# Attention's first weights, rope and output weights loaded during the first feed-forward stage; first unit projected in two forms

**Trace summary.** The page is one execution under the profiler, slowest core; times in us unless marked ns, Lnnn a source line. Parts: engine busy times, 40 slices in busy tenths (PEclk is TensorE's granted clock), DMA queues, the critical chain, the costliest instruction groups (busy, mean ns, idle before and its releaser), DMA issues. The chain is left out here.

```text
span 526.1 us, 7104 instructions; the slowest of 8 cores (521.2 to 526.1 us)
## 1 busy us (share of the span) xinstructions
PE 467.4 (89%) x2191; PEld 303.1 (58%) x2191; DVE 367.3 (70%) x616; ACT 286.8 (55%) x467; POOL 264.1 (50%) x193
## 2 busy tenths in 40 slices
PE   1979999999999378699999999999999928799995
PEld 1857788888886265344444444444445416588883
DVE  4587987777776638879788878787851364378663
ACT  3684666666654434255555655555443225867772
POOL 1348766666664311338475656656371201456653
PEclk9997999999999669589999999999999965999998
DMA  6208356765440621220212212111010017097610
GB/s 170 63 15 196 108 151 182 170 166 154 128 110 1 182 55 40 50 51 20 52 44 49 56 35 61 31 51 41 22 22 0 22 29 219 10 208 241 162 47 21
DMA packets 31077, 45.17 MB, mean 86 GB/s; under 512 B 9344, under 2 KB 20608, under 8 KB 30912
## 3 DMA queue, kind: packets, MB, share of 16 engines
q1 hardware_dynamic: 31040, 44.72, 33.1%
HBM read 37.70 MB, written 0.68 MB: 73 GB/s over the span
## 5 line engine op out<-in xcount | busy, mean ns | idle before, releaser
L274 POOL TENSOR_TENSOR ffn_h_lo<-ffn_h,ffn_h_hi 128x512 fp32r<-128x512 f32 x62 | 80.1, 1293 | 63.1 <-ACT ffn_h_hi L330 63.1
L906 ACT ACTIVATE attn_p<-attn_st 128x1024 f32<-128x1024 f32 x64 | 65.5, 1023 | 56.6 <-PE attn_st L1180 55.1
L1006 DVE TENSOR_REDUCE attn_mx<-attn_max 128x2 f32<-128x1024 f32 x60 | 73.1, 1219 | 32.7 <-PE attn_max L1148 32.7
L498 PE MATMUL ffn_bank<-ffn_x_hi,ffn_w_hi 128*128 128x512 f32 x192 | 77.6, 404 | 0.0
L499 PE MATMUL ffn_bank<-ffn_x_hi,w_lo 128*128 128x512 f32 x192 | 77.5, 403 | 0.0
L500 PE MATMUL ffn_bank<-ffn_x_lo,ffn_w_hi 128*128 128x512 f32 x192 | 76.3, 397 | 0.0
L415 DVE TENSOR_TENSOR ffn_sgc<-ffn_bank,ffn_cw_wide 128x512 f32<-128x512 f32 x72 | 49.7, 690 | 32.6 <-ACT ffn_bank L357 32.0
L330 ACT ACTIVATE ffn_h_hi<-ffn_h 128x512 fp32r<-128x512 f32 x96 | 60.0, 625 | 17.1 <-DVE ffn_h L418 11.9
L357 ACT ACTIVATE ffn_bank<-ffn_bank 128x512 f32<-128x512 f32 x72 | 41.9, 582 | 50.0 <-PE ffn_bank L500 49.8
L1190 PE MATMUL attn_o_ps<-attn_p,attn_vp 128*64 128x512 f32 x256 | 69.0, 618 | 0.1
L828 POOL TENSOR_TENSOR attn_acc_p<-attn_acc_p,attn_p 128x1024 f32<-128x1024 f32 x22 | 58.3, 2649 | 11.1 <-ACT attn_p L906 10.7
(11 more groups left out here) (193 smaller groups left out, 859.4 us busy)
## 6 DMA issues: line engine op xcount, KB each, us to landing
ffn_cw_wide<-routing SPq DMA_DIRECT2D x72, 256.0 KB, 4.1
ffn_raw<-in_w_pairs SPq DMA_DIRECT2D x64, 192.0 KB, 6.9
attn_t<-attn_t SPq DMA_DIRECT2D x96, 64.0 KB, 2.0
attn_rden<-softmax_sums SPq DMA_DIRECT2D x14, 128.0 KB, 3.3
attn_w_raw<-in_w_kq SPq DMA_DIRECT2D x8, 128.0 KB, 2.6
attn_rope<-in_rope SPq DMA_DIRECT2D x1, 1024.0 KB, 7.1
x_sb<-in_x SPq DMA_DIRECT2D x2, 256.0 KB, 3.6
attn_p<-in_w_v SPq DMA_DIRECT2D x1, 512.0 KB, 4.7
```

What stands on the lines that cost most here:

```text
L274: nc.gpsimd.tensor_tensor(h_lo[:, i % H_RING, :], h[:, i % H_RING, :], h_hi[:, i % H_RING, :].bitcast(F32), ALU.subtract).then_inc(lo_done, 1)
L498: nc.tensor.matmul(out, hi, mov_hi, start=first, stop=False, **kw)
L906: nc.scalar.activation(p[:, g % RING, :, :], st[:], ACT.Exp, scale=HD ** -0.5).then_inc(exp_done, 1)
L1006: nc.vector.tensor_reduce(mx[:, qt, :, kh], max_out(U, n)[:], AX.X, ALU.max).then_inc(max_read, 1)
```

**Old kernel.**

- time before, median of 3 runs: 528.04 us (526.82 to 528.38)
- the profiled execution: its time, its span on the slowest core (core 0): 527.88 us, 526.1 us
- spans of the 8 cores: 521.2 to 526.1 us
- busy share of the span: TensorE, VectorE, ScalarE, GpSimd: 89%, 70%, 55%, 50%
- last update of x in the first feed-forward stage ends: 173.16 us
- first attention instructions: 173.45 us
- DMA traffic from 158 to 171 us; from 172 to 187 us: 1 GB/s; 163 GB/s
- first half of the turned input copied by ScalarE (x_hi): 180.10 us, for 0.58 us
- main score product of step 0 starts: 221.65 us

**Task.**

```python
x = x + 0.5 * ffn(layernorm(x))        # 64 experts, 8 of them chosen per token, and a shared one
q, k, v = heads(layernorm(x) @ qkv_w + qkv_b)
q, k = rope(q), rope(k)                # r0 = t0*cos - t1*sin; r1 = t1*cos + t0*sin
attn = softmax(q @ k.T / sqrt(64))
x = x + (attn @ v) @ out_w + out_b
x = x + 0.5 * ffn(layernorm(x))
```

**Patch.** Attention's rope table, value weights, output weights and first query and key weights are loaded by the first feed-forward stage's DMA queue, behind its own loads, into an arena that both stages use. One semaphore, for all five loads, lets attention begin with them.

The first unit's items are projected twice, with the weights as they are and with weights whose columns are exchanged, and VectorE rotates them straight out of PSUM; the DMAs and GpSimd take no part in this unit. The step list begins at g = -9. Four of the 16 groups of value products come ahead of it and twelve between the maxima; all of them are copied out by ScalarE, from two banks in place of three. The value bias's product with the output weights, and its additions, move from before the steps to steps 1 and 2.

```diff
-        kept_sg, kept_up = sb("kept_sg", [P, loose, BANK]), sb("kept_up", [P, loose, BANK])
+        kept_sg, kept_up = arena[:, 0:loose, :], arena[:, loose:2 * loose, :]
...
+            if early_loads is not None:
+
+                sp.wait_ge(h_done, weighted(loose - 1))
+                early_loads(sp)
...
-SPLIT_HIGH_AT, SPLIT_LOW_AT, LOAD_AT = -23, -22, -30
+SPLIT_HIGH_AT, SPLIT_LOW_AT, LOAD_AT = -23, -22, -25
 RECIPS = QT
-FIRST, LAST = ITEM_AT[0], KB * (UNITS - 2) + NORM_AT + 1
-
-V_GROUPS, V_BANKS = 2 * KB, 3
-V_FROM, V_STEP = -13, 4
+FIRST, LAST = PAIRS_FROM, KB * (UNITS - 2) + NORM_AT + 1
+
+V_GROUPS, V_BANKS = 2 * KB, 2
+V_AT = {-9: 1, -8: 1, -7: 2, -6: 1, -5: 2, -4: 2, -3: 2, -2: 1}
+V_BEFORE = V_GROUPS - sum(V_AT.values())
 DIMS = HEADS * HD
 
 OUT_FROM, EARLY_OUT = KB * (UNITS - 1), UNITS - 2
-BIAS_AT = V_FROM
+BIAS_AT = 1
+EXCHANGED = UNITS
...
+ARENA = {"rope": (0, 4), "wo": (4, 6), "p": (6, 14), "t": (14, 18), "acc_p": (18, 20)}
+ARENA_SIZE = 20
+EARLY_LOADS = 16 * 5
+
+
+def attention_loads(sp, dram, arena, early_in):
+
+    flat = arena[:].rearrange("p a b -> p (a b)")
+    at = lambda name: ARENA[name][0] * BANK
+    wv_at, we_at, w0_at = at("p"), at("p") + 2 * BANK, at("p") + 2 * BANK + 2 * P
+    for dst, src in ((flat[:, at("rope"):at("rope") + 2 * SEQ].rearrange("p (a b) -> p a b", b=SEQ), dram["rope"]),
+                     (flat[:, wv_at:wv_at + DIMS], dram["w_v"]),
+                     (flat[:, w0_at:w0_at + 2 * P], dram["w_kq"][0]),
+                     (flat[:, we_at:we_at + 2 * P], dram["w_kq"][EXCHANGED]),
+                     (flat[:, at("wo"):at("wo") + UNITS * P].rearrange("p (a b) -> p a b", b=P), dram["wo"])):
+        sp.dma_start(dst, src).then_inc(early_in, 16)
...
-        v_ps = [st[:, 0, :], st[:, 1, :], o_ps[:]]
+        v_ps = [o_ps[:], misc[:]]
+        item_ps = [proj[:], turned[:], turned[:]]
+        exchanged_ps = [st[:, 0, :], st[:, 1, :], proj[:]]
...
-        v_wide = p[:, 2, :, :].rearrange("p a (u m) -> p (a u) m", m=P)
-
-        const_in, wv_in = sem("const_in"), sem("wv_in")
+        v_wide = oc[:].rearrange("p a (u m) -> p (a u) m", m=P)
+        we_raw, w0_raw = p[:, 1, 0, 0:2 * P], p[:, 1, 0, 2 * P:4 * P]
+        we_hi, we_lo = (q_hi[2][:, n * 2 * P:(n + 1) * 2 * P] for n in range(2))
+        sines = [t[:, 0, 0, :], t[:, 0, 1, :], t[:, 1, 0, :]]
...
-            sp.dma_start(wv_raw, dram["w_v"]).then_inc(wv_in, 16)
-            for U in range(2):
-                sp.dma_start(w_raw[:, U, :], dram["w_kq"][U]).then_inc(w_in[U], 16)
-            for dst, src in ((rope[:], "rope"), (qk_bias[:], "qk_bias"),
-                             (v_bias[:], "v_bias"), (out_b[:], "out_b"), (wo[:], "wo")):
+            sp.dma_start(qk_bias[:], dram["qk_bias"]).then_inc(bias_in, 16)
+            sp.dma_start(w_raw[:, 1, :], dram["w_kq"][1]).then_inc(w_in[1], 16)
+            for dst, src in ((v_bias[:], "v_bias"), (out_b[:], "out_b")):
                 sp.dma_start(dst, dram[src].partition_broadcast(P) if src == "out_b" else dram[src]).then_inc(const_in, 16)
 
             def load(U):
 
-                sp.wait_ge(w_split, U - 1)
+                sp.wait_ge(w_split, U)
...
+            act.wait_ge(early_in, EARLY_LOADS)
+            nc.scalar.activation(w_hi[:, 0, :], w0_raw, ACT.Copy).then_inc(w_half, 1)
+            nc.scalar.activation(we_hi, we_raw, ACT.Copy).then_inc(w_half, 1)
...
+            def widen():
+                act.wait_ge(const_in, 16 * 2)
+                nc.scalar.activation(v_wide, v_bias[:].unsqueeze(2).broadcast_to([P, UNITS, P]), ACT.Copy).then_inc(wide_done, 1)
+
+            for v in range(2):
+                values_out(v)
+            high_part(0, 0)
+            for v in range(2, 4):
+                values_out(v)
+            high_part(0, 1)
+            for v in range(4, V_BEFORE):
+                values_out(v)
             for g in range(FIRST, LAST):
+                if g == FIRST + 2:
+                    high_part(0, 2)
+                if g == 0:
+                    widen()
...
+            def first_item(j):
+
+                cols, q = half_cols(ITEM[j][1]), int(ITEM[j][0] == "q")
+                dve.wait_ge(proj_done, j + 1)
+                if j == 0:
+                    dve.wait_ge(bias_in, 16)
+                    dve.wait_ge(early_in, EARLY_LOADS)
+                nc.vector.scalar_tensor_tensor(sines[j], exchanged_ps[j], qk_bias[:, EXCHANGED, q:q + 1], rope[:, 1, cols],
+                                               ALU.add, ALU.mult).then_inc(first_sin, 1)
+                nc.vector.scalar_tensor_tensor(item_ps[j], item_ps[j], qk_bias[:, 0, q:q + 1], rope[:, 0, cols],
+                                               ALU.add, ALU.mult).then_inc(cos_done, 1)
+                dve.wait_ge(first_sin, j + 1)
+                dve.wait_ge(cos_done, j + 1)
+                nc.vector.tensor_tensor(item_ps[j], item_ps[j], sines[j], ALU.add).then_inc(add_done, 1)
...
+            for j in range(2):
+                first_item(j)
+            for j in range(2):
+                low_part(0, j)
             for g in range(FIRST, LAST):
+                if g == FIRST + 1:
+                    first_item(2)
+                if g == FIRST + 3:
+                    low_part(0, 2)
                 if item_at(g - LOW_AFTER) is not None:
                     low_part(*item_at(g - LOW_AFTER))
                 if item_at(g - TERM_AFTER) is not None:
                     cos_term(*item_at(g - TERM_AFTER))
                 if item_at(g - ADD_AFTER) is not None:
                     add_terms(*item_at(g - ADD_AFTER))
-                for v in v_at(g):
-                    if v_on_dve(v):
-                        values_out(v)
-                if g == BIAS_AT:
+                if g == BIAS_AT + 1:
...
+            def first_project(j):
+
+                kind, half = ITEM[j]
+                if j == 0:
+                    pe.wait_ge(w_split, 2)
+                if j == 2:
+                    pe.wait_ge(hi_done, 2)
+                    pe.wait_ge(lo_done, 2)
+                pe.wait_ge(xt_hi, half + 1)
+                xh, xl = x_hi[:, half_cols(half)], x_lo[:, half_cols(half)]
+                at = {"k": 0, "q": 1}[kind] * P
+                forms = ((item_ps[j], w_hi[:, 0, at:at + P], w_lo[:, 0, at:at + P]),
+                         (exchanged_ps[j], we_hi[:, at:at + P], we_lo[:, at:at + P]))
+                for out, hi, lo in forms:
+                    nc.tensor.matmul(out, hi, xh, start=True, stop=False)
+                    nc.tensor.matmul(out, lo, xh, start=False, stop=False)
+                pe.wait_ge(xt_evac, half + 1)
+                for out, hi, lo in forms:
+                    last = nc.tensor.matmul(out, hi, xl, start=False, stop=True)
+                last.then_inc(proj_done, 1)
+
             def project_values(v):
                 n, half = divmod(v, 2)
                 if v == 0:
                     pe.wait_ge(wv_split, 1)
                 pe.wait_ge(xt_evac, n // BLOCK + 1)
 
-                before = v - V_BANKS
-                if before >= 0:
-                    pe.wait_ge(v_dve if v_on_dve(before) else v_act, before // 2 + 1)
+                wait(pe, v_act, v - V_BANKS + 1)
...
-                    last = nc.tensor.matmul(out_ps[0][:, 0:P], v_wide[:, u, :], wo[:, u, :], start=(u == 0), stop=(u == UNITS - 1))
+                    last = nc.tensor.matmul(misc[:, 0:P], v_wide[:, u, :], wo[:, u, :], start=(u == 0), stop=(u == UNITS - 1))
                 last.then_inc(vb_done, 1)
 
             def max_scores(U, n):
@@ -1138,10 +1219,9 @@
 
                     pe.wait_ge(hi_done, ITEMS * U + 2 + kh)
                 if at == 0:
-                    pe.wait_ge(bias_done, 1)
+                    pe.wait_ge(xt_evac, KH)
                 if at == 1:
-                    pe.wait_ge(v_dve, V_GROUPS // 2)
-                    pe.wait_ge(v_act, V_GROUPS // 2)
+                    pe.wait_ge(first_sin, 2)
...
+            first_project(0)
+            first_project(1)
+            for v in range(V_BEFORE):
+                project_values(v)
             for g in range(FIRST, LAST):
                 if main_at(g) is not None:
                     scores(g)
+                if unit_at(g, TURN_AT) is not None:
+                    turn_max(unit_at(g, TURN_AT))
                 if pair_at(g) is not None:
                     max_scores(*pair_at(g))
-                if unit_at(g, TURN_AT) is not None:
-                    turn_max(unit_at(g, TURN_AT))
+                if g == FIRST:
+                    first_project(2)
...
+    exchanged = np.arange(P).reshape(2, 2, PAIR_ROWS)[:, ::-1].reshape(P)
+    first = kq[0].reshape(P, 2, P)[:, :, exchanged].reshape(1, P, 2 * P)
+    kq = np.concatenate([kq, first])
+    kq_bias = np.concatenate([kq_bias, kq_bias[exchanged, 0:1]], axis=1)
```

(96 more changed lines are left out.)

15 lines of the change are left out of this document (4 added, 11 removed).

**Forecast.** The run-up to the first main scores was taken as a chain of three limits: loads, partition copies, row maxima. 8 to 10 us gained there, 1.5 to 2 given back, net 6 to 9: 520.8 us, range 517.0 to 525.5.

**After the run.** Run time went down by 1.8%.

The changed kernel takes 518.59 us (median of 4 runs, 516.71 to 519.91) beside 527.43 us for the kernel before: ratio 0.9823, 95% interval 0.9803 to 0.9842, so 8.84 us less by the medians.

A forecast was written before the change was run, and what follows sets the result against it.

The forecast's parts named there:

- the wait for the output weights: Start of attention: ScalarE stands 3.37 us for these weights, TensorE behind it; with early loads this should go.
- The second item's high part: First unit's rotation: without partition copies it ends at 190 to 192 us in place of 204.3, 12 to 14 us earlier.
- The maxima: Row maxima before the first main scores: 18 to 20 us in place of 15.5, with more work on VectorE and TensorE.
- The first main scores: End of the run-up: first main score product at 211 to 214 us in place of 221.65, 8 to 10 us earlier.
- given back in the main loop: Main loop, where TensorE is full: bias products, two VectorE additions and a ScalarE copy move in, costing 1.5 to 2 us.
- The way to the other side: Run-up's 67 products stay at low clock, 29 us; first scores at 220 us, kernel 529.5 us; slower given 0.05.

**Why the prediction was right, and where its steps were off.**

The prediction was 520.8 us, 517.0 to 525.5, and the time is 518.59 us.

**The main cause.** The stretch between the first feed-forward stage and the first main scores became 10.85 us shorter (48.05 to 37.20 us) and the main steps 1.85 us longer. About 3.0 us of the 10.85 are the early loads, with GpSimd's work on the value weights held back: with these two alone the stretch took 45.05 us. The other 7.85 us came when two parts were put in together: the projection in two forms, with which the bias work (the value bias's products with the output weights, and the bias additions) moves into the steps, and the value products' new place between the row maxima. With early loads and two forms, but all values ahead of the maxima, the stretch took 44.40 us; with the values between, but the first unit rotated through partition copies, 44.75 us; with both 37.20. Before, the value products filled the time in which the first item's copies were on their way, so two waits lay side by side: without the copies, VectorE stood 8.95 us for the value products; with the values moved, TensorE stood 4.31 us for the copied item. Only when both went did the first maximum come 16.05 us into the stage, against 23.90 with the values moved alone, 25.45 with two forms alone, and 28.60 with neither.

How much of the 7.85 us is the bias work's is open, as it was not moved by itself. Counted to the last exponential, which takes it in either way, the pair gives 5.65 us; two forms alone lose 1.75 us, and the values moved alone lose 0.55, less than the cores of one execution differ. With the values moved alone the bias work also held VectorE for 2.87 us, so by estimate up to that much of its 44.75 us may be the bias work's and not the copies'.

**The loads: the wait for the output weights should go.** It went; the five loads land 8.6 us before attention on the profiled core. Loading early alone gave only 1.25 us, as GpSimd's 2.34 us instruction on the value weights then ran beside VectorE's normalising and stretched one 0.34 us instruction to 2.48 us. The changed kernel has a wait for that, which the prediction passed over. With two forms and late loads the stretch took 38.85 us, so early loading is worth 1.65 us there in the profiled execution; by the medians of all runs that kernel took 3.4 us longer.

**The second item's high part 12 to 14 us earlier, without the copies between partitions.** It came 15.4 us earlier, counted from the start of the stage on core 0 (15.5 in place of 30.9 us): the term that was mis-sized. The two forms did bring it: with the values left ahead of the maxima it still came 15.8 us into the stage (median over the cores), against 27.7 with the copies. Two readings were off. GpSimd's 8.66 us of idle time were put down to the copies, but of that time 3.7 us had gone by when the first of them was issued, behind ScalarE's wait for the output weights (timeline of the kernel before, core 0):

```profile
186.74 0.58 SPq L771 DMA_DIRECT2D attn_t<-attn_t  x1
```

From there to GpSimd's start at 191.68 are 4.94 us. And the high part was not held by the copies alone: with them kept and early loads, GpSimd had that item's sine term at 193.55 us and its high part was written at 202.70, held by the copies of the value groups and the bias additions. What the prediction left out is what stands next: with the high part early but all values ahead, the first maximum product still waits for them, at 199.11 us. It entered the place of the values as a cost alone; the gain of the two forms needed it. The time came out all the same, since the change moves the values anyway.

**The maxima, 18 to 20 us in place of 15.5.** The 15.5 us run from the second item's high part to the negation of the maxima (204.33 to 219.76). After, it was 20.4 us (191.36 to 211.76), 0.4 above the range, with the value products between and VectorE no longer full. The first main scores were forecast 8 to 10 us earlier; the stretch is 10.85 us shorter, as the high part came 1.4 us earlier than the range had it.

**1.5 to 2 us given back in the main loop, by the bias work.** 1.85 us measured, and with the bias work left out the steps took 2.15 us less. The second and third exponentials are 4.37 us apart with it and 2.39 without.

**The way to the other side: the stretch's products at the low clock, 529.5 us.** Its sum is too high: the first scores at 220 us would still be 1.65 us earlier than at 221.65, and with 1.5 to 2 us given back that makes about the old 528 us. It did not happen: the granted clock was 0.99 from 192 to 213 us, the 2.4 GHz level, with TensorE busy 17.57 of 21 us; before, with TensorE busy 8.82 of 16 us, it was 0.67. The Trainium skill, TensorE: Matmul & The Clock Gate, section "What's actually happening", says that the default state is throttled "and activity releases the throttle"; these two stretches agree.

**What to carry to other kernels.**

Where filler work covers a wait, neither need cost much by itself: here taking away the wait alone or moving the filler alone took 0.65 and 0.3 us off the stretch, both together 7.85 us (with the bias work moved as well). So ask, for each wait that a change removes, what stands next in the same engine's order. And an earlier load starts its first user earlier too: look at what that user will then run beside.

**What the runs showed of the hardware.**

- A VectorE instruction of 0.34 us took 2.47 to 2.48 us on all eight cores while GpSimd ran an instruction of 2.34 us on other tiles; with that held back, none took more than 0.76 us, beside a GpSimd instruction of 0.82 us.
- The early loads took 8.6 to 10.1 us each from issue to landing, with the core's DMA engines 95% busy from 154 to 163 us; the same rope table issued at the start of attention took 5.6 us, with them 81% busy from 173 to 180 us.
